# Count points, first products and their mask in a routed feed-forward kernel

### What does this kernel compute?

```python
router_scores = softmax(xt @ Wr + br)          # 4096 tokens x 64 experts
fs = _grouped_routing_scores(router_scores)    # sorted per expert, groups of 64 tokens, best 1024 groups kept,
                                               # others 0; later divided by (row sum + 1e-6)
up   = einsum('td,edh->teh', xt, Wup) + bup    # 64 experts x 32 hidden = 16 tiles of 128 rows
gate = einsum('td,edh->teh', xt, Wgate) + bgate
h = silu(up) * gate * fs[:, :, None]
out = einsum('teh,ehd->td', h, Wdown) + fs @ bdown
```

### What was edited?

The eight count matmuls stand behind halves 118 to 125, one each, instead of 117, 118, 120, 121, 123, 124, 126 and 127. GpSimd multiplies the products of units 0 and 1 by the scores not yet masked, after its products of units 60 and 61, into the ring slots of `hid`. VectorE then masks each of these two in one operation once the threshold is known, and masks the scores of the first two chunks behind them. Unit 2 is formed as before. The ring is turned by two slots; ScalarE's wait for the last product moves from ahead of its first work of the second stage to its first `round_high`, and two waits of TensorE move from ahead of the second stage to the row sums. The low parts of the scores are taken behind units 2 and 3 (before: 1 and 3).

```diff
-COUNT_AFTER = (117, 118, 120, 121, 123, 124, 126, 127)
+COUNT_AFTER = tuple(range(118, 126))
+FIRST_AFTER = (60, 61)
...
+        def hid_at(q):
+            return hid[:, (q + 2) % RING]
...                                                     # gpsimd, in the loop over units
+                if q in FIRST_AFTER:
+                    i = FIRST_AFTER.index(q)
+                    pool.wait_ge(cmp_done, 1)
+                    pool.wait_ge(scores_dup, 64)
+                    pool.wait_ge(fetched[i], 16)
+                    nc.gpsimd.tensor_tensor(flat(hid_at(i)), flat(back[:, i]), gated[:, 0:2 * CH],
+                                            ALU.mult).then_inc(first_made, 1)
...                                                     # scalar
-            act.wait_ge(pair_made, UNITS)
...
                 act.wait_ge(hid_ready, SPLIT[j] + 1)
+                if j == 0:
+                    act.wait_ge(pair_made, UNITS)
...                                                     # vector, in hidden(n)
-                    if n == 0 and k < 3:
+                    if n == 0 and k < 2:
+                        dve.wait_ge(first_made, k + 1)
+                        v.scalar_tensor_tensor(out=flat(hid_at(q)), in0=gated[:, 0:2 * CH], scalar=vth[:, 2:3],
+                                               in1=flat(hid_at(q)), op0=ALU.is_ge,
+                                               op1=ALU.mult).then_inc(hid_ready, 1)
+                        if k == 1:
+                            dve.wait_ge(hid_ready, 2)
+                            keep(0)
+                            keep(1)
+                        continue
+                    if n == 0 and k == 2:
                         dve.wait_ge(kept_ready, 2)
                         factor = gated[:, 0:2 * CH]
...
-                    if n == 0 and k in (1, 3):
-                        keep_low(k // 2)
+                    if n == 0 and k in (2, 3):
+                        keep_low(k - 2)
...
-            keep(0)
-            keep(1)
             for n in range(NPAIR):
                 hidden(n)
...                                                     # tensor
-            pe.wait_ge(silu_ready, UNITS)
-            pe.wait_ge(gate_kept, UNITS)
...
                     if n in (1, 3) and k == 1:
+                        pe.wait_ge(silu_ready, UNITS)
+                        pe.wait_ge(gate_kept, UNITS)
```

More of the change, by code:

```diff
@@ L393, in build @@
         kept_ready = sem("kept_ready")
+        first_made = sem("first_made")
         kept_hi_ready = sem("kept_hi_ready")
@@ L437, in product_at, with flat @@
             return (stay[0], stay[1], stay[2])[i // 3][:, i % 3]
+        def hid_at(q):
+            return hid[:, (q + 2) % RING]
+        def flat(view):
+            return view.rearrange("p s c -> p (s c)")
         def product_in(q):
@@ L589, in _ @@
                     pool.wait_ge(down_mm, SPLIT[j - 2] + 1)
-                nc.gpsimd.tensor_tensor(hid_lo[:, j % 2], hid[:, q % RING], hid_hi[:, j % 2].bitcast(F32),
+                nc.gpsimd.tensor_tensor(hid_lo[:, j % 2], hid_at(q), hid_hi[:, j % 2].bitcast(F32),
                                         ALU.subtract).then_inc(low_made, 1)
@@ L822, in round_high @@
                 act.wait_ge(hid_ready, SPLIT[j] + 1)
+                if j == 0:
+                    act.wait_ge(pair_made, UNITS)
                 if j >= 2:
                     act.wait_ge(down_mm, SPLIT[j - 2] + 1)
-                nc.scalar.activation(hid_hi[:, j % 2], hid[:, SPLIT[j] % RING], ACT.Copy).then_inc(high_made, 1)
+                nc.scalar.activation(hid_hi[:, j % 2], hid_at(SPLIT[j]), ACT.Copy).then_inc(high_made, 1)
             nc.scalar.activation(wdown_hi[:, :, :], odd_down, ACT.Copy).then_inc(wdown_high, 1)
@@ L1321, in hidden @@
                         dve.wait_ge(gated_ps, 2 * n + 2)
-                    v.tensor_tensor(hid[:, q % RING].rearrange("p s c -> p (s c)"),
-                                    product_in(q).rearrange("p s c -> p (s c)"),
-                                    factor, ALU.mult).then_inc(hid_ready, 1)
-                    if n == 0 and k in (1, 3):
-                        keep_low(k // 2)
+                    v.tensor_tensor(flat(hid_at(q)), flat(product_in(q)), factor, ALU.mult).then_inc(hid_ready, 1)
+                    if n == 0 and k in (2, 3):
+                        keep_low(k - 2)
                     if n == 0 and k in (5, 7):
@@ L1680, in serve @@
                         for s in range(2):
-                            last = mm(into[s], wdown_sb[:, k], hid[:, q % RING, s], start=(k == 0),
+                            last = mm(into[s], wdown_sb[:, k], hid_at(q)[:, s], start=(k == 0),
                                       stop=(k == KT - 1))
@@ L1690, in serve @@
                     if n in (1, 3) and k == 1:
-                        first = 2 * (n - 1)
-                        pe.wait_ge(kept_lo_ready, first + 4)
-                        for c in range(first, first + 4):
+                        c0 = 2 * (n - 1)
+                        pe.wait_ge(silu_ready, UNITS)
+                        pe.wait_ge(gate_kept, UNITS)
+                        pe.wait_ge(kept_lo_ready, c0 + 4)
+                        for c in range(c0, c0 + 4):
                             last = mm(bank[5][0:NCH, :], row_sel[:, NCH * c:NCH * (c + 1)],
-                                      kept[:, CH * c:CH * (c + 1)], start=(c == first), stop=(c == first + 3))
+                                      kept[:, CH * c:CH * (c + 1)], start=(c == c0), stop=(c == c0 + 3))
                         last.then_inc(den_rows, 1)
```

### Where does the old version spend its time?

One profiled execution on the slowest core, in us unless ns is written; L12 is line 12 of the kernel. 1 busy time (PEld: TensorE's weight loads), 2 busy tenths in 40 slices (PEclk: granted clock), 3 DMA queues, 4 the chain that ended last, 5 costly groups with the idle time before them and its releaser, 6 DMA issues.

```text
span 467.9 us, 5139 instructions
## 1 busy us (share of the span) xinstructions
PE 423.9 (91%) x1632; PEld 283.8 (61%) x1632; DVE 400.7 (86%) x781; ACT 261.8 (56%) x402; POOL 259.9 (56%) x123
## 2 busy tenths in 40 slices
PE   2889998999859999999999999989659999899995
PEld 2564457545747777777777777766525656565563
DVE  5996676499779999999999999997999779997782
ACT  4228743224877887788778877763535234442421
POOL 0000217500026898889888988883637764776652
PEclk9989997999969999999999999997959999999999
DMA  8723000000049444444445777300049987992003
GB/s 261 282 108 112 1 0 2 0 1 0 1 125 235 179 181 180 180 181 179 181 179 224 271 269 269 136 0 0 2 141 317 312 309 237 346 329 77 0 1 90
DMA packets 26221, 69.01 MB, mean 147 GB/s; under 512 B 2769, under 2 KB 11601, under 8 KB 25426
## 3 DMA queue, kind: packets, MB, share of 16 engines
q1 hardware_dynamic: 21696, 66.56, 39.9%
q10 hardware_dynamic: 4498, 2.12, 1.6%
HBM read 37.21 MB, written 29.36 MB: 142 GB/s over the span
## 4 chain that ended last, share of the span: by engine, by line
DVE 51%; PE 34%; issue 7%; ACT 4%; POOL 3%; DMA 1%; SPq 0%; DVEq 0%; ACTq 0%; POOLq 0%
PE keys_ps L1681 9%; DVE keys_ps L1152 6%; DVE keys L1156 5%; DVE keys_ps L1153 5%; DVE keys L1155 5%; PE keys_ps L1540 4%; POOL hid_lo L590 3%; PE keys_ps L1675 3%; DVE keys_ps L1134 3%; DVE keys L1135 2%; PE keys_ps L1676 2%; PE keys_ps L1677 2%; PE keys_ps L1410 2%; DVE hid L1322 2%; PE wide_ps L1516 2%
## 5 line engine op out<-in xcount | busy, mean ns | idle before, releaser
L574 POOL TENSOR_TENSOR held<-silu,gate 128x1024 f32<-128x1024 f32 x56 | 134.4, 2406 | 32.6 <-ACT gate L777 28.2
L590 POOL TENSOR_TENSOR hid_lo<-hid,hid_hi 128x1024 fp32r<-128x1024 f32 x31 | 73.7, 2382 | 42.4 <-ACT hid_hi L825 42.4
L774 ACT ACTIVATE silu<-wide_ps,cols_sb 128x1024 f32<-128x1024 f32 x64 | 71.6, 1119 | 35.1 <-PE wide_ps L1614 35.1
L777 ACT ACTIVATE gate<-wide_ps,cols_sb 128x1024 f32<-128x1024 f32 x64 | 71.6, 1118 | 18.5 <-PE wide_ps L1614 18.5
L825 ACT ACTIVATE hid_hi<-hid 128x1024 fp32r<-128x1024 f32 x31 | 32.8, 1058 | 71.9 <-DVE hid L1322 67.8
L1681 PE MATMUL keys_ps<-hid,wdown_sb 128*128 128x512 f32 x132 | 64.8, 617 | 7.5 <-DVE hid L1322 7.5
L1322 DVE TENSOR_TENSOR hid<-back,wide_ps 128x1024 f32<-128x1024 f32 x49 | 57.8, 1214 | 10.4 <-issue 9.8
L1612 PE MATMUL wide_ps<-h2hi,wup_hi 128*128 128x512 f32 x128 | 57.7, 451 | 2.2 <-ACT probt L735 2.2
L1612 PE MATMUL wide_ps<-h2hi,wgate_hi 128*128 128x512 f32 x128 | 52.0, 406 | 0.0
L1614 PE MATMUL wide_ps<-h2lo,wup_hi 128*128 128x512 f32 x128 | 51.6, 403 | 0.0
L1613 PE MATMUL wide_ps<-h2hi,wup_lo 128*128 128x512 f32 x128 | 51.6, 403 | 0.0
(11 more groups left out here) (257 smaller groups left out, 846.5 us busy)
## 6 DMA issues: line engine op xcount, KB each, us to landing
spill<-held SPq DMA_DIRECT2D x52, 512.0 KB, 2.7
back<-spill SPq DMA_DIRECT2D x52, 512.0 KB, 4.4
x_sb<-in_x SPq DMA_DIRECT2D x8, 256.0 KB, 5.4
tabi_sb<-in_tabi SPq DMA_DIRECT2D x1, 2048.0 KB, 11.6
gated<-probt SPq DMA_DIRECT2D x4, 512.0 KB, 7.5
out_y<-res ACTq DMA_DIRECT2D x16, 128.0 KB, 2.0
w_raw<-in_wup SPq DMA_DIRECT2D x1, 1024.0 KB, 4.8
w_raw<-in_wgate SPq DMA_DIRECT2D x1, 1024.0 KB, 7.1
```

The costliest lines, as they stand in the source:

```text
L574: nc.gpsimd.tensor_tensor(product_at(q).rearrange("p s c -> p (s c)"), silu[:, q % 2], gate[:, q % 2], ALU.mult).then_inc(pair_made, 1)
L590: nc.gpsimd.tensor_tensor(hid_lo[:, j % 2], hid[:, q % RING], hid_hi[:, j % 2].bitcast(F32), ALU.subtract).then_inc(low_made, 1)
L774: nc.scalar.activation(silu[:, q % 2], wide_ps[0][:, :], ACT.Silu, bias=cols_sb[:, V_UP + k:V_UP + k + 1]).then_inc(silu_ready, 1)
L777: nc.scalar.activation(gate[:, q % 2], wide_ps[1][:, :], ACT.Identity, bias=cols_sb[:, V_GATE + k:V_GATE + k + 1]).then_inc(gate_kept, 1)
```

### How long did it take before?

| | before |
|---|---|
| time, median of 3 runs | 467.03 us (466.56 to 467.41) |
| time of the profiled execution | 469.68 us |
| its span | 467.9 us |
| TensorE busy | 423.9 us (91%) |
| VectorE busy | 400.7 us (86%) |
| ScalarE busy | 261.8 us (56%) |
| GpSimd busy | 259.9 us (56%) |
| chain that ended last, by engine | VectorE 51%, TensorE 34%, issue 7%, ScalarE 4%, GpSimd 3% |
| GpSimd product, 128 x 1024, mean | 2.406 us |
| VectorE `hid`, 128 x 1024, mean | 1.214 us |
| mean granted TensorE clock | 0.958 |

### What happened to the run time?

The edit cost 0.85% of the run time.

| | before | after |
|---|---|---|
| time, median of 5 runs each | 466.56 us (465.85 to 467.41) | 470.26 us (469.73 to 472.28) |
| time of the profiled execution | 469.68 us | 469.73 us |
| its span | 467.9 us | 467.9 us |
| TensorE / VectorE busy | 423.9 / 400.7 us | 421.7 / 402.7 us |
| ScalarE / GpSimd busy | 261.8 / 259.9 us | 261.6 / 265.5 us |

The changed kernel is slower: ratio 1.0085, 95% interval 1.0059 to 1.0111, or 3.7 us by the medians. The two profiled spans are equal, since the profiled execution of before is 3.1 us over its timed median and that of after the fastest of its five; in 31 further timed runs the kernel before falls into two groups, 22 at 465.8 to 467.8 us and 9 at 469.2 to 471.9 us, and this profile of it belongs to the upper one.

The account below looks back on a forecast made before the run. The prediction took one VectorE chain (search rounds, mask, first hidden tiles), then TensorE, as the bound. 2.6 + 0.2 - 0.7 = 2.1 us, less 1 us for clock, gave 467.0 - 1.1 = 465.9 us, range 462.5 to 469.2 us.

Parts of the forecast that it names:

- The search: Search rounds on VectorE: one count behind each half removes a 2.56 us wait, so the threshold comes about 2.6 us sooner.
- The start of the second stage: VectorE behind the threshold: unit 2 finished after 7.7 us instead of 7.9, including one added GpSimd stall of 2.4 us.
- The low part behind unit 2: Start of the second stage: unit 3 waits 0.7 us more for the low part moved behind unit 2.
- The clock: TensorE early in the second stage: it idles again ahead of units 2 and 3, for which 1 us is taken back.
- The other side: Second stage: GpSimd stalls VectorE twice, TensorE restarts at half clock at unit 3 (some 2 us): 469.0 us; slower given 0.33.

### Why was the prediction wrong?

The forecast was 465.9 us; the kernel takes 470.26 us, 3.7 us over before instead of 1.1 under it.

**The main cause.** The last count now stands behind half 125, so that halves 126 and 127 come behind it, and GpSimd's last product, which before ended 0.02 us ahead of the threshold, runs behind it. There GpSimd now has two operations to do, that product and the low part of the down weights, where before it had one, while VectorE masks products and scores. The masks read two operands from SBUF, and so does GpSimd: two masks of 512 columns took 5.53 us in place of 1.42. TensorE idled meanwhile and ran units 2 to 4 partly at its low clock. From the threshold to unit 6 of the second stage the kernel took 21.35 us, against 17.30 us in a second trace of before, taken at 467.33 us; with the count points alone moved, 21.23 us. That is 4.05 us lost: 2.41 us up to the end of the first low part (14.97 against 12.56 us), and 1.64 us from there to unit 6. The threshold itself came 1.59 us sooner than in that trace (335.94 against 337.53 us). The sum, 2.4 us to within a tenth, is the difference of the two spans (467.9 and 465.5 us). The medians differ by 3.7 us: that profiled run of before was 0.8 us above its median and the one of after 0.5 us below its own. Where in the kernel these 1.3 us lie no trace shows.

**The search: the wait did go, but its size was wrong. This is the first failed step.** The forecast took 2.56 us of waiting for the third count as what one count behind each half would save, and 2.6 us as the threshold's gain. But the length of that wait was read from one profiled execution, which at 469.68 us was 2.65 us over the timed median that stood beside it. In a second profile of the same kernel, at 467.33 us, the wait was 0.81 us and the threshold came 1.91 us earlier. Against that run the gain was 1.6 us, not 2.6. The forecast subtracted from the median the wait of a slower run. The wait also followed the clock, of which the forecast said nothing here: with the old count points the granted clock was 0.50 to 0.54 from 316 to 319 us in each of three traces, with the new ones 1.00 in each of five. Whether the spacing of the counts or the clock removed the wait is open.

**The start of the second stage: the stall was named and counted once; there were two. This is the second failed step.** The forecast had unit 2 finished 7.7 us behind the threshold, with one stall of 2.4 us; it was 9.42 us (before: 7.9). The last product stalled the first mask of scores, the low weights the second. With the low weights taken off GpSimd, unit 6 began 2.13 us sooner behind the threshold, and the kernel took 468.54 us. The forecast named two GpSimd operations in this stretch and gave no reason why the second should cost nothing; by the times of the trace GpSimd's waiting operation ran between two masks. The Trainium skill (SBUF — State Buffer, "SBUF: two separate sides") has VectorE operations with two SBUF inputs and GpSimd operations share a port pair as an exclusive lock, held for the whole instruction. By that rule the traces agree: 5.53 us for two masks with two GpSimd operations in the stretch, 3.40 us with one.

**The low part behind unit 2.** It was priced at 0.7 us and cost 0.74 us from unit 2's end to the start of unit 3 (345.36 to 346.10 us); before, unit 3 began 0.09 us ahead of unit 2's end. This step held, to within 0.15 us.

**The clock.** The forecast took 1 us for it. With TensorE kept at work by matmuls that nothing reads, the granted clock stayed at 1.00 and 1.62 us came back (468.30 us). The mechanism was right and the term too small: this is the third failed step. The Trainium skill (TensorE: Matmul & The Clock Gate, "What's actually happening") says that the throttled state is the default and that activity releases it; the trace agrees, with 0.57 and 0.50 granted in windows behind idle times of 4.33 and 2.09 us.

**The sum.** For search, stalls, low part and clock the forecast had 2.6 + 0.2 - 0.7 - 1 = 1.1 us gained. Against the second trace of before it came to 1.6 - 1.6 - 0.8 - 1.6 = -2.4 us, a loss.

**The other side.** The forecast's way to a slower kernel was two stalls and half clock at unit 3, for 469.0 us. That is in the main what happened, and it was held to be the less likely. It too counted on a search gain that was 1 us too large: with 1.6 us it gives 470.0 us. The products formed early on GpSimd did not help to pay: with them and the old count points the kernel took 469.79 us. In its trace GpSimd's longer queue ended behind the search and delayed the threshold's last step (1.13 us for an operation on one column): the threshold came at 338.39 us, 0.86 us later than in the second trace of before. Why that median is so high while its profiled run took 468.54 us stays open.

With both costs taken away (low weights left out, TensorE kept at work) unit 6 began 17.56 us behind the threshold and the kernel took 466.03 us, ratio 0.9954 to before, interval 0.9920 to 0.9988. So the two costs account for nearly all of the 4.05 us (3.79 us came back); what the faster search gains then shows in the time.

### What carries over to other kernels?

Compare the profiled execution's own time with the timed median before a wait is taken from its rows: where it lies higher, some of the waits in it may be what the median does not have. When work is moved ahead of a serial point, list what is pushed behind it; a search finished 1.6 us sooner was worth less than the one product that then met the masks beside the weight split, and the low clock behind them. Count the operations of GpSimd in a stretch, each as one full stall of VectorE's operations that read SBUF twice, and look for VectorE work that does not (a factor from PSUM) to put beside them: two tiles of 128x1024 with such a factor took 2.35 us at 348.08 us, although GpSimd worked from 348.56 us on.

### What did the runs show of the hardware?

- Two VectorE masks in a row do not keep GpSimd out: a GpSimd operation that waits runs between them, and the second mask waits for its full length. Two masks of 0.71 us took 5.53 us beside two GpSimd operations of about 2.4 us.
- Even an operation on one column waits: the threshold's last minimum took 0.47 us where GpSimd was finishing a product, 1.13 us where it had more of it left. In each of the eight traces it ends within 0.02 us behind GpSimd's product.
- The kernel before has two levels of time with the same code: of 31 runs 22 lay at 465.8 to 467.8 us with mean granted clocks of 0.963 to 0.977, and 9 at 469.2 to 471.9 us with 0.954 to 0.962. The traces of one run at each differ in the search (21.95 and 20.21 us) and in the granted clock there (0.50 and 1.00 in the window from 319 to 322 us). The changed kernel's five runs lay at 469.7 to 472.3 us.
- Six to nine matmuls that nothing reads kept the granted clock at 1.00 through stretches in which it otherwise fell to 0.57 and 0.50, and cost nothing that the span shows.
